# Adding exponential blocks on GpSimd before TensorE sums them, in a masked attention layer

## What was changed

For three chunks in four (the first three of each half), GpSimd adds the two blocks of each pair of heads into a new ring `e_sum` of three slots, and TensorE runs the denominators on the sum, one iteration later than before. The fourth chunk of a half is done as before. A slot of e_sb whose group is summed is freed by GpSimd's addition. The subtract-and-scale of the output rows is done by ScalarE as a multiply-and-add, with a bias (-mean times rstd) that VectorE works out. In the first batch, ten of the 24 conversions of adjacency strips on GpSimd stand between its additions.

```diff
+SUMS = 3
...
-YN_AT, AFFINE_AT = 20, 28
+YN_AT, AFFINE_AT = (19, 21), 28
...
+        e_sum = sb("e_sum", [P, SUMS, 2, TW])
...
+        SUMMED = GPH - PAIRS
+
+        def sum_of(n):
+
+            h, i = divmod(n, GPH)
+            return h * SUMMED + i if i < SUMMED else None
...
+            def sum_blocks(b, g):
+
+                n = b * GROUPS + g
+                q = sum_of(n)
+                if q is None:
+                    return
+                pool.wait_ge(exp_done, KPC * (n + 1))
+                if q >= SUMS:
+                    h, i = divmod(q - SUMS, SUMMED)
+                    pool.wait_ge(sums_done, h * CPH + i // PAIRS + 1)
+                pool.tensor_tensor(e_sum[:, q % SUMS], e_sb[:, KPC * n % ES], e_sb[:, (KPC * n + 1) % ES], ALU.add)\
+                    .then_inc(esum_done, 1)
...
-            for m in range((T - 1) * STRIPS):
+            for m in range((T - 1) * STRIPS - LATE):
                 convert_strip(m)
             for b in range(nb):
                 for k in groups_of(b):
                     for bb, kk in alive(b, k):
                         for where in range(2):
                             for half, i in picked(kk - 1, where):
                                 add_to_ctx(bb, half * GPH + i)
+                    if 1 <= k <= GROUPS:
+                        sum_blocks(b, k - 1)
+                        if b == 0 and k <= LATE:
+                            convert_strip((T - 1) * STRIPS - LATE + k - 1)
+                    for bb, kk in alive(b, k):
                         affine(bb, kk)
...
# ScalarE, in follow()
+                for i in range(2):
+                    t = tile_at(k, YN_AT[i])
+                    if t is not None:
+                        n = b * T + t
+                        act.wait_ge(stats2_done, n + 1)
+                        for j in (2 * i, 2 * i + 1):
+                            ins = act.activation(hy[:, n % 2, j, :], hy[:, n % 2, j, :], ACT.Identity,
+                                                 bias=nmr2[:, j:j + 1], scale=rs2[:, j:j + 1])
+                        if i:
+                            ins.then_inc(yn_done, 1)
...
# VectorE, clip()
                 if n >= ES:
                     dve.wait_ge(num_done, (n - ES) // KPC + 1)
-                    dve.wait_ge(sums_done, (n - ES) // SPC + 1)
+                    q = sum_of((n - ES) // KPC)
+                    if q is None:
+                        dve.wait_ge(sums_done, (n - ES) // SPC + 1)
+                    else:
+                        dve.wait_ge(esum_done, q + 1)
...
# VectorE, norm_output()
+                    if b or t:
+                        dve.wait_ge(yn_done, b * T + t)
...
-                for i in range(2):
-                    t = tile_at(k, YN_AT + i)
-                    if t is not None:
-                        n = b * T + t
-                        for j in (2 * i, 2 * i + 1):
-                            ins = dve.tensor_scalar(hy[:, n % 2, j, :], hy[:, n % 2, j, :], mv2[:, j, 0:1],
-                                                    rs2[:, j:j + 1], ALU.subtract, ALU.mult)
-                        if i:
-                            ins.then_inc(yn_done, 1)
+                        if part == 3:
+                            dve.scalar_tensor_tensor(out=nmr2[:, :], in0=mv2[:, :, 0], scalar=-1.0, in1=rs2[:, :],
+                                                     op0=ALU.mult, op1=ALU.mult).then_inc(stats2_done, 1)
...
# TensorE, denominators()
-                for kb in range(KPC):
+                q = sum_of(PAIRS * n)
+                if q is None:
+                    for kb in range(KPC):
+                        for hd in range(H):
+                            ins = pe.matmul(psD[32 * hd:32 * hd + 32, :], hot[:, c, :],
+                                            e_sb[:, (SPC * n + KPC * (hd // 2) + kb) % ES, hd % 2, :],
+                                            start=False, stop=kb == KPC - 1, skip_group_check=True)
+                else:
+                    pe.wait_ge(esum_done, q + PAIRS)
                     for hd in range(H):
-                        ins = pe.matmul(psD[32 * hd:32 * hd + 32, :], hot[:, c, :],
-                                        e_sb[:, (SPC * n + KPC * (hd // 2) + kb) % ES, hd % 2, :],
-                                        start=c == 0 and kb == 0, stop=c == CPH - 1 and kb == KPC - 1,
-                                        skip_group_check=True)
+                        ins = pe.matmul(psD[32 * hd:32 * hd + 32, :], hot[:, c, :], e_sum[:, (q + hd // 2) % SUMS, hd % 2, :],
+                                        start=c == 0, stop=False, skip_group_check=True)
                 ins.then_inc(sums_done, 1)
...
-                    if k % 2 == 0 and 2 <= k <= GROUPS:
+                    if k % 2 and 3 <= k < GROUPS + 2 and sum_of(k - 3) is not None:
+                        denominators(b, (k - 3) // 2)
+                    if k % 2 == 0 and 2 <= k <= GROUPS and sum_of(k - 2) is None:
                         denominators(b, (k - 2) // 2)
```

More of the change, by code:

```diff
@@ L150, in layer0 @@
         mv2 = sb("mv2", [P, TB, 2])
-        rs2 = sb("rs2", [P, TB])
+        rs2, nmr2 = sb("rs2", [P, TB]), sb("nmr2", [P, TB])
         tmp2 = sb("tmp2", [P, TB])
@@ L184, in layer0 @@
         numcopy_done = sem("numcopy_done")
+        esum_done = sem("esum_done")
         sums_done = sem("sums_done")
@@ L197, in layer0 @@
         y_done = sem("y_done")
+        stats2_done = sem("stats2_done")
         yn_done = sem("yn_done")
```

## What the kernel has to compute

```python
# --- layer 0 ---
h = jnp.maximum(_layernorm(x, axis=-1), 0.0)
q, k, v = ...                                # 4 heads of 64
kc = k.reshape(B, H, Nc, CHUNK, Dh)          # CHUNK = 256, Nc = 8
vc = v.reshape(B, H, Nc, CHUNK, Dh)
scores = jnp.einsum('bhnd,bhjcd->bhnjc', q, kc) / jnp.sqrt(Dh)
scores = jnp.clip(scores, -10.0, 10.0)
scores = jnp.where(mask == 0, -10.0, scores)
attn = jax.nn.softmax(scores, axis=-1)       # over c, within one chunk
ctx = jnp.einsum('bhnjc,bhjcd->bhnd', attn, vc)
out = ctx @ Wo.T + bo + h
out = (out - mu) * jax.lax.rsqrt(var + EPS) * gamma + beta
x = x + out
# --- layer 1: graph attention with a leaky-relu score, on x ---
```

## Baseline

| | |
|---|---|
| median of 3 runs | 4822.62 us (4819.26 to 4823.42) |
| profiled execution, its own time | 4819.66 us |
| profiled execution, span | 4817.9 us |
| TensorE matmul busy | 4575.7 us, 95% |
| VectorE busy | 3709.2 us, 77% |
| ScalarE busy | 2922.5 us, 61% |
| GpSimd busy | 1975.9 us, 41% |
| granted TensorE clock, mean | 0.984 |

### One profiled run, no edit

How to read it: one execution, slowest core, us unless ns; L and a number is a source line. 1 busy time by engine, 2 the same in 40 slices (tenths; PEclk the granted TensorE clock), 3 DMA queues, 4 the chain that set the end, 5 groups by cost and what they waited for, 6 DMA issues and landing times. The chain is left out here.

```text
span 4817.9 us, 86405 instructions
## 1 busy us (share of the span) xinstructions
PE 4575.7 (95%) x35848; PEld 2664.0 (55%) x35848; DVE 3709.2 (77%) x5119; ACT 2922.5 (61%) x3370; POOL 1975.9 (41%) x1414
## 2 busy tenths in 40 slices
PE   7999999999999999999999999849999999999998
PEld 3334334333333433433433433239999999999998
DVE  5786786777677678678678667758989889889896
ACT  4554554555455355355455455438888878888785
POOL 3232232223232133223223222425767657566685
PEclk9999999999999999999999999969999999999999
DMA  5001000000000000000100000011212212022111
GB/s 197 1 10 36 10 10 27 19 10 26 13 11 23 18 10 18 27 10 10 36 10 10 10 18 10 14 51 34 76 35 67 62 42 75 31 67 69 35 58 45
DMA packets 126984, 161.02 MB, mean 33 GB/s; under 512 B 8832, under 2 KB 109184, under 8 KB 126592
## 3 DMA queue, kind: packets, MB, share of 16 engines
q1 hardware_dynamic: 126592, 155.49, 10.1%
HBM read 121.64 MB, written 33.83 MB: 32 GB/s over the span
## 5 line engine op out<-in xcount | busy, mean ns | idle before, releaser
L503 ACT ACTIVATE e_sb<-e_sb 128x1024 f32<-128x1024 f32 x1024 | 1082.6, 1057 | 1115.5 <-DVE e_sb L603 1078.5
L603 DVE SCALAR_TENSOR_TENSOR e_sb<-psS,mask 128x1024 f32<-128x1024 f32 x1024 | 1203.8, 1217 | 435.6 <-PE psS L744 434.4
L1335 PE MATMUL psA<-xy,ring_p 128*128 128x195 bf16 x8192 | 1399.3, 248 | 19.6 <-DVE red L1215 19.6
L1335 PE MATMUL psA<-xy,ring_s 128*128 128x195 bf16 x8192 | 1399.0, 248 | 0.0
L1135 ACT ACTIVATE ring_s<-eiB,ejb 128x1024 int8<-128x1024 f32 x1024 | 1088.5, 1135 | 8.8 <-PE psA L1335 8.8
L744 PE MATMUL psS<-qT,kT 64*128 64x512 f32 x4096 | 1042.5, 613 | 3.0 <-DVE e_sb L603 3.0
L757 PE MATMUL psN<-e_sb,v_sb 128*32 128x512 f32 x8192 | 992.6, 602 | 0.0
L391 POOL TENSOR_TENSOR ctxT<-ctxT,num 128x512 f32<-128x512 f32 x384 | 490.5, 1278 | 1130.4 <-DVE num L582 857.7
L1335 PEld LDWEIGHTS psA<-xy,ring_p 128*128 128x128 fp8e4 x8192 | 799.5, 98 | 24.9 <-DVE red L1215 22.6
L1335 PEld LDWEIGHTS psA<-xy,ring_s 128*128 128x128 fp8e4 x8192 | 798.6, 97 | 8.0 <-issue 0.2
L744 PEld LDWEIGHTS psS<-qT,kT 64*128 64x128 f32 x4096 | 407.0, 186 | 519.8 <-issue 390.7
(11 more groups left out here) (106 smaller groups left out, 4052.4 us busy)
## 6 DMA issues: line engine op xcount, KB each, us to landing
eiB<-ei_between SPq DMA_DIRECT2D x64, 512.0 KB, 4.1
xin<-x SPq DMA_DIRECT2D x32, 512.0 KB, 3.8
xr<-x SPq DMA_DIRECT2D x32, 512.0 KB, 4.8
x_between<-hy SPq DMA_DIRECT2D x32, 512.0 KB, 3.1
xin<-x_between SPq DMA_DIRECT2D x32, 512.0 KB, 5.5
xo<-x_between SPq DMA_DIRECT2D x32, 512.0 KB, 4.4
out<-o_sb SPq DMA_DIRECT2D x32, 512.0 KB, 5.3
xr<-adjT SPq DMA_DIRECT2D x24, 512.0 KB, 4.3
```

Source lines behind the costliest of these rows:

```text
L503: act.activation(e_sb[:, n % ES], e_sb[:, n % ES], ACT.Exp, scale=SCALE).then_inc(exp_done, 1)
L603: dve.scalar_tensor_tensor(out=e_sb[:, n % ES], in0=psS[:, s % 2], scalar=-CLIP_RAW, in1=mask[:, kb, cols][:, None, :].to_broadcast([P, 2, ...
L1335: ins = pe.matmul(psA[:, i % BANKS, br * PARTS * XW:(br + 1) * PARTS * XW], part[:, n % RING, k, tt * TW + j * P:tt * TW + (j + 1) * P], x ...
```

## Expected

The prediction took TensorE to bound the kernel through the first layer, with the second untouched. From 4823 us it took 176 for halved denominators and added 20 for waits: about 4667 us, between 4635 and 4720.

## Measured

New time over old: 0.9768, so faster.

| | before | after |
|---|---|---|
| median | 4823.02 us (4819.26 to 4823.72) | 4710.64 us (4708.91 to 4711.06) |
| ratio, 95% interval | | 0.9768 (0.9751 to 0.9785) |
| span of the profiled execution | 4817.9 us | 4708.5 us |
| first weight load of the second layer's accumulation, from the start | 3235.3 us | 3127.1 us |
| TensorE, VectorE, ScalarE, GpSimd busy, whole span | 4575.7, 3709.2, 2922.5, 1975.9 | 4426.7, 3764.8, 2985.5, 2880.7 |

The change saved 112.4 us. All but one or two of them lie in the first layer: the second layer's accumulation starts 108.2 us earlier in the profiled execution after, and the two spans differ by 109.4.

The account below looks back on a forecast made before the run.

Parts of the forecast that it names:

- TensorE bounds the first layer: In 400 us of the first layer's steady part TensorE is busy for 391.66 us, so only its work or waits move the end.
- What goes, 176 us: First layer's denominator matmuls: three chunks in four multiply one block in place of two, saving 176 us over 192 chunks.
- The sums come in time: Each GpSimd addition has over one iteration (some 5.3 us) before its matmul, e_sb's ring four; neither sums nor slots late.
- GpSimd's price, some 910 us, and about 60% of the layer: GpSimd adds 384 blocks of 128x1024 at 2.4 us, some 910 us, bringing it from 27% to about 60% busy.
- What is given back, 20 us: VectorE's small SBUF operations wait for GpSimd's additions, delaying the clip and TensorE: 0.5 to 1 us for each of 32 tiles.
- The rescale on ScalarE: ScalarE gets 128 rescales of the output rows, 0.59 us each, into its idle half; VectorE loses as many.
- The way to a slower end, the clip held by GpSimd: 1024 clips on VectorE each take a third more, some 400 us; VectorE bounds, near 4950 us; chance of slower 0.05.

## Review

### Why the prediction came out as it did

The prediction was 4667 us (4635 to 4720), faster. The measured time, 4711, is faster and within the range, but 44 us above the forecast, and the predicted saving of 156 us was 112.

**The main cause of the measured gain is the halved denominator matmuls.** They fell from 486.8 to 321.5 us of TensorE's time, 165 us, in a layer where TensorE was busy for 391.7 of 400 us. With all other parts of the change kept but TensorE's denominators taken from all blocks again, at their old place, the kernel took 4852.3 us against 4710.6. Of the 165 us, 57 were given back within the layer, whose end moved by 108. The gain needs the other half of the change too, the rescale on ScalarE: without it the same halved denominators are worth 9 us.

- **TensorE bounds the first layer:** right. After the change it was still busy for 385.9 of 400 us.
- **What goes, 176 us:** somewhat too large. It was taken as half of the 1.83 us between the starts of a chunk's denominators and what followed. The half that is left takes 0.97 us from its start to the next matmul (1.04 us of busy time), so a chunk saves 0.86 us, and 192 of them 165.
- **The sums come in time:** right. TensorE waited 6.5 us for sums in all, and the clip 1.4 us for a slot in seven batches.
- **GpSimd's price, some 910 us, and about 60% of the layer:** right; 384 additions took 917.5 us, and GpSimd was busy for 1814 of the first 3022 us.
- **What is given back, 20 us:** this is the step that failed. The mechanism was named rightly: VectorE's small operations end with GpSimd's addition, and the clip behind them comes late. Its size was a guess of 0.5 to 1 us for each of 32 tiles, with a clip that has 1 to 2 us to spare. The waits before scores rose from 3.0 to 59.1 us: 23 waits of 2.4 us, each behind two small steps in a row held to 2.28 us, where nothing was left to spare. With the denominators not halved and at their old place, the same held steps cost TensorE 1.0 us a place (22.9 us in all), so much of that time was lost by the change on TensorE itself. Nothing in the sum stood for the clock: behind 19 of the 23 waits it was granted at half for 3.4 us, and the scores' busy time rose by 27.9 us. Against these 84 us stand 26 us fewer waits before the small matmuls that spread the inverted denominators. Placed one or two iterations earlier, where GpSimd adds no blocks, the same small operations cost no waits before scores beyond the 3.0 us of the kernel before, and the kernel took 4655.3 us. With GpSimd's additions cut in halves it took 4681.4.
- **The rescale on ScalarE:** given no weight in the sum; this was the other miss. Alone it is worth 11 us (4809.7). But without it the sums are worth 9 us and not 112 (4812.0): the rescales on VectorE stand beside GpSimd's additions, take 1195 ns in place of 586, and hold the normalizing and clipping back by up to 4.4 us. Two iterations later the same rescales left the kernel at 4736.0 us. The two halves of the change belong together.
- **The way to a slower end, the clip held by GpSimd:** it didn't occur. The clip has one operand in PSUM and took 1215 ns, 1217 before.

### What to carry to other kernels

Before work goes to GpSimd, look on VectorE for operations whose operands all lie in SBUF, however small, and see what stands behind each of them: its price is up to the length of GpSimd's longest single operation, for each such operation in a row, and it falls on everything behind it in VectorE's order. Move such operations to iterations without GpSimd work, or to ScalarE, or cut GpSimd's operations shorter; an operation like the clip, with one operand in PSUM and one in SBUF, wasn't held here and need not be moved. Work taken from the bounding engine also takes away the time that the others had to spare: the same held steps cost TensorE 1.0 us a place with all its denominators and 2.4 after the change. And price a wait of TensorE by what its clock does after it as well: here 19 of 23 waits of 2.4 us were followed by 3.4 us at half clock, and the scores took 27.9 us longer, 1.2 us for each wait.

### What the runs showed of the hardware

- A 128x4 operation on VectorE with two SBUF operands takes 0.16 us alone and 2.28 us when GpSimd's 128x1024 addition has begun 0.1 us before it. The rescale of 128x256, which has one SBUF tensor and two column scalars, takes 0.40 us alone and is held as well (4.82 us for two). The Trainium skill ("SBUF — State Buffer", Who interferes with whom) says that a VectorE instruction with two SBUF inputs, or one in a mode that uses both ports, and a GpSimd instruction that reads SBUF exclude each other for the whole of the one that began first, and that one with at most one SBUF input outside those modes isn't touched. The trace agrees for the small steps, which have two SBUF inputs, and for the clip, which has one and took 1215 ns as before. That the rescale runs in a mode that uses both ports no run here shows; that it is held, the trace does.
- Two GpSimd operations of half the length don't hold VectorE through both: a held step took 1.20 us in place of 2.28, the mean of the small step fell from 868 to 496 ns, and TensorE's longest wait for the clip from 2.5 to 1.4 us.
- The clock did not fall with the start or the end of a wait. After 2.43 us of idleness it was granted in full for one more us of matmuls and then at half for 3.4 us. In the kernel with the rescale back on VectorE, 4.39 us of idleness had it at half 0.6 us before the matmuls came back, and it stayed there for 6.8 us; the next scores took 3.77 us for seven records. Behind the 23 waits of 1.35 to 1.38 us in the kernel with halved additions it stayed at full, but in the kernel before the change it fell to half for 3.4 us behind five of seven waits of 1.45 us.
- GpSimd's additions of two 128x1024 blocks took 2388 ns, and those of 128x512 1291 ns, so cutting one in two costs 0.19 us.
